# A graph attention stage: scale steps as another instruction, an earlier high copy, and GpSimd's work in another order

## What was changed

Some `tensor_scalar` and copy instructions of VectorE become `scalar_tensor_tensor` with the same result: the scale steps of the normalisation (`eps` is a small constant tile for them), and the four that make the unit rows of chunk 6. The epsilon products (`epsu`) leave the scale steps and are made once, behind the unit rows. ScalarE makes the first yH before the exponents of row block 1, the second behind the first of these, and the other three exponents between the batches of super-block 0. GpSimd normalises chunk 2 ahead of one mask and chunk 3 ahead of its second staging, and leaves chunk 4 to VectorE. VectorE makes the low unit rows of chunks 6 and 7 ahead of the mask step that they stood behind.

```diff
-    X1_BY_POOL = 5
+    X1_BY_POOL = 4
...
+        eps = sb("eps", [D, 1])
...  (GpSimd)
             mask_bias(0, 1, 0, 3)
+            normalise(1, 2)
             mask_bias(0, 1, 1, 4)
             pool.wait_ge(unitL_ready, BK)
             stage_unit(1, 0)
             for h in range(2):
                 mask_bias(1, 0, h, 5 + h)
             low_of_x(4, 0)
-            normalise(1, 2)
             low_of_x(4, 1)
+            normalise(1, 3)
             stage_unit(1, 1)
+            mask_bias(1, 1, 0, 7)
             low_of_x(4, 2)
-            mask_bias(1, 1, 0, 7)
-            normalise(1, 3)
             mask_bias(1, 1, 1, 8)
-            low_of_x(4, 3)
-            normalise(1, 4)
-            for c in range(HBK, BK):
+            for c in range(HBK - 1, BK):
                 low_of_x(4, c)
...  (ScalarE, in super_block)
+                    if not before and k in (0, 2, 4):
+                        exponent(1, 1, 1 + k // 2)
...  (ScalarE, ahead of the super-blocks)
-            for r in range(2):
-                for c in range(NCH):
-                    exponent(r, r, c)
-                    if r == 1 and c in (0, 2):
-                        high_of_x(1, c // 2)
+            for c in range(NCH):
+                exponent(0, 0, c)
+            high_of_x(1, 0)
+            exponent(1, 1, 0)
+            high_of_x(1, 1)
...  (VectorE, scale_step)
-                    dve.tensor_scalar(mean[:, lo:hi], m, 0.5, None, ALU.mult)
-                    dve.tensor_scalar(v, raw_m2, 1.0 / D, LN_EPS, ALU.mult, ALU.add)
+                    dve.scalar_tensor_tensor(out=mean[:, lo:hi], in0=m, scalar=-0.5, in1=m, op0=ALU.mult, op1=ALU.add)
+                    dve.scalar_tensor_tensor(out=v, in0=raw_m2, scalar=1.0 / D, in1=eps[:, 0:1].to_broadcast([D, hi - lo]),
+                                             op0=ALU.mult, op1=ALU.add)
...
-                    dve.tensor_scalar(n2, n2, TINY, None, ALU.max)
+                    dve.scalar_tensor_tensor(out=n2, in0=n2, scalar=TINY, in1=n2, op0=ALU.max, op1=ALU.max)
...
-                    count(dve.tensor_scalar(r, q, 0.5, None, ALU.mult))
+                    count(dve.scalar_tensor_tensor(out=r, in0=q, scalar=-0.5, in1=q, op0=ALU.mult, op1=ALU.add))
...
-                    dve.tensor_scalar(epsu[:, lo:hi], unorm[:, lo:hi], COS_EPS, None, ALU.mult)
-                    dve.tensor_copy(rstd[:, lo:hi], s3[:, 0, lo:hi])
+                    dve.scalar_tensor_tensor(out=rstd[:, lo:hi], in0=s3[:, 0, lo:hi], scalar=1.0, in1=s3[:, 0, lo:hi],
+                                             op0=ALU.mult, op1=ALU.max)
...
+            count(dve.memset(eps[:], LN_EPS))
...  (VectorE, unit rows of chunk 6)
-                ins = dve.tensor_scalar(unit_rows[HBK - 2][:, b % BPB * D:(b % BPB + 1) * D], block(xrow, b),
-                                        mean[:, b:b + 1], s3[:, 1, b:b + 1], ALU.subtract, ALU.mult)
+                ins = dve.scalar_tensor_tensor(out=unit_rows[HBK - 2][:, b % BPB * D:(b % BPB + 1) * D], in0=block(xrow, b),
+                                               scalar=mean[:, b:b + 1], in1=s3[:, 1, b:b + 1].to_broadcast([D, D]),
+                                               op0=ALU.subtract, op1=ALU.mult)
             ins.then_inc(unit_by_dve, 1)
+            count(dve.scalar_tensor_tensor(out=epsu[:], in0=unorm[:], scalar=COS_EPS, in1=unorm[:], op0=ALU.mult, op1=ALU.min))
...  (VectorE, in super_block)
-                    if not before and k in (2, 4, 6):
-                        x_rows_1(X1_BY_POOL + k // 2 - 1)
+                    if not before and k in (0, 2, 4, 6):
+                        x_rows_1(X1_BY_POOL + k // 2)
...  (VectorE, ahead of the super-blocks)
             for m in range(2 * NCH):
-                mask_chunk(0, m)
                 if m < QB:
                     unit_low(HBK + QB + m)
+                mask_chunk(0, m)
```

## The computation

```python
def _L1_gnn_ref(x, adj, beta):
    norm2 = jnp.linalg.norm(x, axis=1, keepdims=True)
    cos = beta * (x @ x.T) / (norm2 @ norm2.T + 1e-07)
    masked = cos + (1.0 - adj) * -1000000000.0
    P = jax.nn.softmax(masked, axis=1)
    return P @ x

x = _layernorm(x + _L0_gnn_ref(x, adj, adj, W1, f1, W2, f2))   # four products with adj
x = _layernorm(x + _L1_gnn_ref(x, adj, beta))
x = _layernorm(x + _L2_gnn_ref(x, adj, ...))                   # one product with adj, a GRU cell
x = _layernorm(x + _L3_gnn_ref(x, adj, W_self, W_neigh))       # one product with adj
```

## Where the time went without the edit

| | |
|---|---|
| time, median of 3 | 1709.5 us (1707.4 to 1711.05) |
| the profiled execution's own time | 1706.25 us |
| its span | 1704.5 us |
| TensorE busy | 1648.2 us, 97% |
| VectorE busy | 1386.8 us, 81% |
| ScalarE busy | 1234.5 us, 72% |
| GpSimd busy | 232.1 us, 14% |
| share of the chain that ended last | TensorE 81%, VectorE 8%, ScalarE 4%, DMA 4%, issue 2%, GpSimd 1% |

### Profiler output for the unedited kernel

How to read it: one execution, slowest core, us unless ns; L and a number is a source line. 1 busy time by engine, 2 the same in 40 slices (tenths; PEclk the granted TensorE clock), 3 DMA queues, 4 the chain that set the end, 5 groups by cost and what they waited for, 6 DMA issues and landing times.

```text
span 1704.5 us, 22279 instructions
## 1 busy us (share of the span) xinstructions
PE 1648.2 (97%) x8530; PEld 1378.2 (81%) x8530; DVE 1386.8 (81%) x1552; ACT 1234.5 (72%) x1255; POOL 232.1 (14%) x252
## 2 busy tenths in 40 slices
PE   7999999999999999977999999999999999999997
PEld 6788888888888888756999999999878867767886
DVE  6888888688768877877788788887888878788897
ACT  6777766576757766777778778877768768667776
POOL 0000000000000000137333333333440000000000
PEclk9999999999999999989999999999999999999999
DMA  9999999899989998981343333444369958849996
GB/s 392 372 363 365 386 336 375 285 388 353 362 296 379 362 356 293 331 323 56 144 149 139 128 135 144 149 149 149 137 245 348 354 193 279 285 150 319 330 328 205
DMA packets 86304, 461.61 MB, mean 271 GB/s; under 512 B 6672, under 2 KB 10928, under 8 KB 57648
## 3 DMA queue, kind: packets, MB, share of 16 engines
q1 hardware_dynamic: 86192, 460.14, 73.5%
HBM read 458.00 MB, written 2.11 MB: 270 GB/s over the span
## 4 chain that ended last, share of the span: by engine, by line
PE 81%; DVE 8%; ACT 4%; DMA 4%; issue 2%; POOL 1%; DVEq 0%; SPq 0%; ACTq 0%; POOLq 0%
PE ps L1237 17%; PE ps L1228 16%; PE ps L1231 16%; PE ps L1322 6%; DVE aL L822 5%; DMA raw<-adjT 4%; PE ps L1337 3%; PE ps L1307 3%; PE ps L1339 3%; PE ps L1309 3%; PE ps L1338 3%; PE ps L1308 3%; ACT aH L502 3%; PE ps L1267 1%; PE ps L1413 1%
## 5 line engine op out<-in xcount | busy, mean ns | idle before, releaser
L822 DVE TENSOR_TENSOR aL<-raw,aH 128x2048 fp32r<-128x2048 f32 (+1 forms) x364 | 826.0, 2274 | 166.3 <-ACT aH L502 163.0
L502 ACT ACTIVATE aH<-raw 128x2048 fp32r<-128x2048 f32 (+1 forms) x364 | 690.6, 1899 | 278.6 <-PE ps L1231 159.2
L1228 PE MATMUL ps<-aH,yH 128*128 128x512 f32 x1472 | 408.8, 400 | 10.0 <-ACT aH L502 9.9
L1237 PE MATMUL ps<-aL,yH 128*128 128x512 f32 x1472 | 399.6, 393 | 12.0 <-DVE aL L822 12.0
L1231 PE MATMUL ps<-aH,yL 128*128 128x512 f32 x1472 | 395.4, 390 | 0.0
L1237 PEld LDWEIGHTS ps<-aL,yH 128*128 128x128 f32 x1472 | 273.6, 188 | 81.8 <-DVE aL L822 26.3
L1228 PEld LDWEIGHTS ps<-aH,yH 128*128 128x128 f32 x1472 | 271.7, 189 | 72.4 <-issue 18.1
L1231 PEld LDWEIGHTS ps<-aH,yL 128*128 128x128 f32 x1472 | 276.6, 188 | 58.8
L1008 DVE TENSOR_TENSOR ptL<-ps,ptH 128x512 fp32r<-128x512 f32 x256 | 176.5, 689 | 83.1 <-ACT ptH L636 80.6
L636 ACT ACTIVATE ptH<-ps 128x512 fp32r<-128x512 f32 x192 | 114.2, 595 | 102.9 <-PE ps L1322 97.9
L1337 PE MATMUL ps<-ptH,yH 128*128 128x256 f32 x512 | 146.3, 286 | 10.1 <-DVE ptL L1008 9.2
(11 more groups left out here) (151 smaller groups left out, 1699.0 us busy)
## 6 DMA issues: line engine op xcount, KB each, us to landing
raw<-adjT SPq DMA_DIRECT2D x364, 1024.0 KB, 6.4
raw<-adj SPq DMA_DIRECT2D x28, 2048.0 KB, 8.1
raw<-adj SPq DMA_DIRECT2D x4, 1024.0 KB, 7.4
kept<-adj SPq DMA_DIRECT2D x2, 2048.0 KB, 13.9
kept<-adjT SPq DMA_DIRECT2D x4, 1024.0 KB, 12.6
xT<-norms SPq DMA_DIRECT2D x1, 2048.0 KB, 7.2
out<-xrow SPq DMA_DIRECT2D x8, 256.0 KB, 4.6
xrow<-x_rows SPq DMA_DIRECT2D x1, 1024.0 KB, 14.6
```

The lines of the kernel that those rows point to most:

```text
L502: ins = nc.scalar.activation(a_tiles(q, t)[0][:, cols], a_source(q, t)[:, cols], ACT.Copy)
L822: ins = dve.tensor_tensor(low[:, cols], a_source(q, t)[:, cols], high.bitcast(F32)[:, cols], ALU.subtract)
L1228: pe.matmul(b, block(yH, k), high[:, c], start=(k == 0), stop=False)
L1237: ins = pe.matmul(b, block(yH, k), low[:, c], start=False, stop=(k == NB - 1))
```

## Forecast, written ahead of the run

From about 748 to 818 us TensorE was taken not as the limit but as waiting on VectorE, ScalarE and GpSimd in turn. Terms of 3 + 3 + 4 = 10 us gave a forecast of 1699.5 us, range 1694 to 1705.

## On the chip

Change in run time: -0.34%.

The changed kernel takes 1702.78 us (median of 20 runs) against 1710.45 us of the kernel before (20 runs). The ratio of the two kernels is 0.9966, 95% interval 0.9957 to 0.9975: 5.8 us faster, with 4.3 to 7.4 us inside the interval. The quotient of the two medians is 0.9955, or 7.7 us, just beyond that interval; the text goes by the ratio. So the stretch is read here from the start of attention, taken as the start of GpSimd's first normalising instruction.

The account below looks back on a forecast made before the run.

Parts of the forecast that it names:

- the forms: End of the first normalisation: the new form is free of GpSimd's hold, 1.6 us off a scale step, 1.4 off unit rows; 3 us.
- a first batch: First turned batch: with three exponents of the second row block behind it, it ends near 773.5 instead of 779.7; about 3 us.
- the sixteen batches: From the first batch until 818.45: 34 to 36 us instead of 38.8, 3 to 5 us less.
- ScalarE's 3.80 us wait for a chunk of GpSimd: Within the sixteen batches: ScalarE's 3.80 us wait for GpSimd's rows disappears.
- a fourth chunk: Within the sixteen batches: VectorE takes one more chunk, costing at most 2.7 us by the unit rows.
- The gain lasts to the end: Behind the changed stretch: TensorE runs without waits, so the gain lasts to the end.

## Review

### Why the prediction was right in its time and wrong in one of its terms

The change gains 5.8 us (ratio 0.9966, interval 0.9957 to 0.9975). The main cause is the new order of the engines' work at the beginning of attention, above all ScalarE's and GpSimd's: with the old instruction forms put back, the orders alone still ran at 0.9969 (0.9953 to 0.9984). The prediction named 1699.5 us, a gain of 10 us made up of 3 us for the forms, 3 us for a first batch (of the sixteen in which the attention weights of the first two row blocks are turned and split) that comes earlier, and 3 to 5 us for the sixteen batches from there on. The measured 1702.78 us lie within its range, 1694 to 1705 us, because that was wide; the gain is little more than half of the forecast one. In the traces of the two kernels the three terms came to 0, 2.2 and 0.7 us.

**The small scale steps of the normalisation and the unit rows (the normalised rows that the scores are taken of) in another form on VectorE, forecast 3 us: nothing. This is the step that failed.** The reading that GpSimd's work holds VectorE up was right; the conclusion that the new form is free of it was not. The 0.15 us of a `scalar_tensor_tensor` beside the held 1.79 us of a `tensor_scalar` showed only that the second instruction came when GpSimd's masks were over: in the changed kernel it is a `scalar_tensor_tensor` that comes first, and it takes 1.78 us, ending with the masks. With the new forms alone the kernel ran at 0.9999 (0.9983 to 1.0014). What counts is what GpSimd does at that moment. With its wide mask instructions held until the unit rows were made, and narrow normalising ones put ahead of them, the same new forms took 0.36 us instead of 1.78 (a scale step) and 1.34 us instead of 2.92 (the four unit rows), and TensorE's scores resumed 3.4 us sooner: the forecast term was there to be had, but by GpSimd's order and not by VectorE's form (that kernel ran at 0.9953, 0.9933 to 0.9972, which overlaps the changed kernel's interval). The Trainium skill, page "SBUF — State Buffer", section "Who interferes with whom", says that a VectorE instruction contends with GpSimd in a 2-port mode, which `tensor_scalar` can enter, and also when it has two SBUF inputs and GpSimd's instruction reads SBUF; then the later one waits for the whole instruction of the other. The new forms have two SBUF inputs, and the trace agrees in the wide instructions: 1.79 us in the one form, 1.78 us in the other. Beside the narrow instructions it does not show a wait for the whole of one: these last 0.8 us each, and the step took 0.36 us there.

**The first batch earlier, forecast 3 us: 4.2 us from ScalarE's order, of which 2.0 us were taken back.** With ScalarE's order alone (the first high copy ahead of the second row block's exponents, three of these between the batches) the first batch came at 31.0 us from the start of attention (GpSimd's first normalising instruction) instead of 35.2 us. In the changed kernel it comes at 33.0 us, because of a part that the prediction had not priced at all: VectorE makes the low parts of the last unit rows ahead of the step that adds the mask to the scores. The first of them waits 1.73 us for ScalarE's copy, the mask step waits behind it, and TensorE's scores wait for the mask step. So the scores resume 0.8 us later, at 17.3 us instead of 16.5 us. The other 1.2 us come on the way to the first batch, where TensorE's granted clock was 0.50, its lower level, through the 5 us behind that point and 0.71 on average with this order put back; how much of them the clock makes was not separated. With only this put back the first batch came at 31.0 us again, and the kernel ran at 0.9953 (0.9935 to 0.9972), an interval that overlaps that of the changed kernel, 0.9957 to 0.9975; the trace of that run staged GpSimd's last rows of the stretch at 58.8 us from the start of attention instead of 61.5 us.

**The sixteen batches, forecast 34 to 36 us instead of 38.8: 38.1 us.** What was named did happen: ScalarE's 3.80 us wait for a chunk of GpSimd is gone, and the rows of the third super-block, which GpSimd stages last in this stretch (the late rows, below) and TensorE's next scores wait for, are staged 4.1 us sooner from the start of attention (61.5 us instead of 65.6). From the first batch to the thirteenth (63.8 us from the start before, 59.7 us after) it is 26.7 us instead of 28.6 us, 1.9 us less. Three things took from it. VectorE's chunks of x went from 6.10 us for three (2.82 + 2.17 + 1.11) to 8.06 us for four (1.17 + 4.09 + 1.69 + 1.11). These 2.0 us are within the 2.7 us that the prediction allowed for a fourth chunk, but the 4.09 us of one chunk exceed the 2.7 us that it took as the most for one: they run beside a mask and a low copy of GpSimd and end with the copy (789.62 us against 789.54 us), the hold again, in the place where GpSimd's new order put its wide work. TensorE's wait for the late rows is as long as before, 3.40 us, because these rows still stand behind the last low copy in GpSimd's list. And the last three batches took 11.4 us instead of 10.2 us, with TensorE's clock at its lower level for longer. This last piece does not follow the orders: in the eight traces of this study these batches took 10.2 to 10.4 us four times and 11.3 to 11.5 us four times, with old orders (10.2 us before, 11.5 us with the new forms alone) and new ones (11.4 us in the changed kernel, 10.4 us with the low unit rows put back) on both sides. The windows of both kernels over that stretch (us, busy time of each engine and number of instructions, granted clock as the third figure from the end), before first:

```profile
810.00:815.00 5.00, 4.41 (x20) 4.00 (x21) 0.34 (x1) 0.96 (x2) 4.67 (x4) 0.66 0.87 370
```

```profile
810.00:815.00 5.00, 5.00 (x18) 4.42 (x19) 0.77 (x2) 1.40 (x2) 4.67 (x5) 0.50 0.82 344
```

**In the traces GpSimd's order pays only beside ScalarE's.** With ScalarE's order alone the late rows were staged 2.5 us sooner, though ScalarE waited 3.92 and 2.67 us for chunks that GpSimd normalised late. With GpSimd's order alone (two chunks normalised earlier, one left to VectorE) they were staged 1.7 us later, since the first batch stayed where it was and a chunk of x was held on VectorE for 6.66 us. Both together, without the low unit rows ahead of the mask step, staged them 6.8 us sooner (58.8 us). The times of the two orders alone, 0.9992 (0.9981 to 1.0004) and 0.9993 (0.9974 to 1.0012), do not part from 1, nor from 0.9985 each, at which the two would simply add up to about the whole gain; and from the start of attention to the end the trace of ScalarE's order alone took 957.4 us, no more than the changed kernel's. So this split rests on single traces, the steadier mark of the late rows above all, and is not shown by the times.

**The gain lasts to the end.** Behind the first super-block nothing gave it back: from the start of attention to the end it is 957.4 us in the changed kernel and 957.1 us with the old forms put back into it, and 960.0 us in the kernel before and 961.5 us with the new forms alone.

**What stays open.** The traces of the kernel before and of the changed one differ by 4.1 us at the late rows and by 2.6 us at the end, the timed runs by 5.8 us (4.3 to 7.4). The part ahead of attention moves by up to 8.3 us between single executions, and the last three batches by about 1 us with TensorE's clock; that one trace of each kernel misses the remaining 2 to 3 us by this scatter was not shown.

### What to carry to other kernels

When an instruction on the critical path is far longer than its size, look at what the neighbouring engine runs at that moment and where both end; another form of the instruction helps only if the new form does not share what the old one waited for, so compare it where it has to wait too, and otherwise move the neighbour's wide work out of the way. An order that puts a small step ahead "because it is needed soon" also puts that step's own wait ahead of everything behind it. A reordering that costs when it is made alone can pay beside another one that takes away the wait it would run into: here GpSimd's order alone staged its last rows of the stretch 1.7 us later, ScalarE's alone 2.5 us sooner, and the two together, with the rest of the change, 4.1 us sooner.

### What the runs showed of the hardware that was not expected

In these traces, how much of a GpSimd instruction holds VectorE goes with its width. Beside GpSimd's normalising instructions (128 elements wide, four in 3.20 us) a chunk of x took VectorE 1.17 us, 0.3 us for each of its four instructions, close to the 1.11 us of a chunk at the end of the stretch, where GpSimd is mostly idle; beside instructions of 512 and 2048 elements a chunk took 4.09 us, and, with GpSimd's new order alone, 6.66 us where four of these followed each other. In the changed kernel's timeline:

```profile
781.18 3.20 POOL L418 TENSOR_SCALAR xrow<-xrow,mean,rstd 128x128 f32<-128x128 f32 x4
781.38 1.17 DVE L1040 TENSOR_SCALAR xrow<-xrow,mean,rstd 128x128 f32<-128x128 f32 x4
...
785.53 4.09 DVE L1040 TENSOR_SCALAR xrow<-xrow,mean,rstd 128x128 f32<-128x128 f32 x4
786.28 1.91 POOL L444 TENSOR_SCALAR kept<-kept 128x2048 f32<-128x2048 f32 x1
```

So a narrow GpSimd instruction, though it lasts 0.8 us by the trace, leaves VectorE nearly free, and a wide one does not.
